# Attention and a mixture of experts on one core: a batch's routing from logits to index ahead of most of the shared expert's steps

**Trace summary.** How to read it: one execution, slowest core, us unless ns; L and a number is a source line. 1 busy time by engine, 2 the same in 40 slices (tenths; PEclk the granted TensorE clock), 3 DMA queues, 4 the chain that set the end, 5 groups by cost and what they waited for, 6 DMA issues and landing times.

```text
span 607.4 us, 8666 instructions
## 1 busy us (share of the span) xinstructions
PE 418.4 (69%) x2948; PEld 198.4 (33%) x2948; DVE 348.0 (57%) x1127; ACT 381.2 (63%) x515; POOL 373.3 (61%) x401
## 2 busy tenths in 40 slices
PE   4688899898998998998997974343056666655100
PEld 4223233333333333333332312242045545444000
DVE  5522777687686696796783565864024343443185
ACT  2799998998998998998999972013012222221046
POOL 3000003777776777767767777777708888888655
PEclk9899999999999999999999995568556675777555
DMA  3699992101000000000000000000055555533496
GB/s 91 178 224 283 234 239 86 51 23 27 13 23 10 5 22 8 3 21 6 3 20 6 2 20 2 21 1 2 1 156 83 88 90 88 87 35 36 69 308 210
DMA packets 83123, 43.64 MB, mean 72 GB/s; under 512 B 13319, under 2 KB 82707, under 8 KB 83072
## 3 DMA queue, kind: packets, MB, share of 16 engines
q1 hardware_dynamic: 61568, 36.18, 23.7%
q0 software_dynamic: 21504, 6.81, 9.8%
HBM read 21.27 MB, written 44.40 MB: 108 GB/s over the span
## 4 chain that ended last, share of the span: by engine, by line
PE 38%; ACT 25%; POOL 11%; DVE 11%; issue 10%; DMA 4%; SPq 0%; ACTq 0%; DVEq 0%; POOLq 0%
ACT large L886 16%; POOL records L490 10%; PE PV L660 9%; PE S L646 6%; PE M L798 5%; PE S L783 4%; PE M L564 3%; ACT OT L871 2%; PE PV L670 2%; PE M L552 2%; POOL sums L508 1%; ACT LR L864 1%; PE PV L792 1%; PE M L593 1%; DVE AK L1416 1%
## 5 line engine op out<-in xcount | busy, mean ns | idle before, releaser
L490 POOL DMA_INDIRECT records<-rec,index x256 | 252.3, 986 | 182.0 <-DVE index L1277 104.3
L886 ACT ACTIVATE large<-S,shift_now 128x1024 f32<-128x1024 f32 x256 | 275.3, 1124 | 22.9 <-PE S L646 22.1
L660 PE MATMUL PV<-large,V 128*9 128x512 f32 x1024 | 135.0, 599 | 0.2 <-ACT large L886 0.2
L508 POOL DMA_INDIRECT sums<-centred,target x64 | 99.2, 1550 | 34.8 <-DVE centred L1436 18.6
L646 PE MATMUL S<-LR 64*128 64x512 bf16 x512 | 98.7, 388 | 20.9 <-ACT large L886 17.8
L646 PEld LDWEIGHTS S<-LR 64*128 64x128 bf16 x512 | 24.3, 93 | 158.7 <-ACT large L886 120.9
L959 ACT ACTIVATE X<-S 128x256 f32<-128x256 f32 x16 | 6.1, 384 | 80.0 <-PE S L783 80.0
L1134 DVE COPY LR<-M 128x1024 bf16<-128x1024 bf16 x42 | 28.7, 683 | 23.5 <-PE M L564 23.5
L798 PE MATMUL M<-large,AK 128*128 128x256 f32 x64 | 29.8, 615 | 9.6 <-DVE AK L1416 9.6
L774 PE MATMUL S<-ident,X 128*128 128x128 f32 x64 | 14.9, 379 | 25.0 <-DMA X<-records 25.0
L783 PEld LDWEIGHTS S<-large,AK 128*128 128x128 f32 x128 | 30.2, 326 | 3.7 <-ACT AK L951 1.1
(11 more groups left out here) (181 smaller groups left out, 683.1 us busy)
## 6 DMA issues: line engine op xcount, KB each, us to landing
records<-blank SPq DMA_DIRECT2D x1, 6176.0 KB, 31.8
X<-records SPq DMA_DIRECT2D x16, 386.0 KB, 3.7
large<-sums SPq DMA_DIRECT2D x24, 256.0 KB, 4.4
sums<-blank SPq DMA_DIRECT2D x2, 2112.0 KB
large<-L_ffn_w_dram SPq DMA_DIRECT2D x2, 2048.0 KB, 19.2
records<-rec,index POOLq DMA_INDIRECT x256, 2.1
X<-L_attn_x_dram SPq DMA_DIRECT2D x8, 256.0 KB, 2.7
sums<-Z SPq DMA_DIRECT2D x8, 256.0 KB
```

The lines of the kernel that those rows point to most:

```text
L490: pool.indirect_dma_start(records, bass.IndirectOffsetOnAxis(ap=index[:, i * TOP + k:i * TOP + k + 1], axis=0), rec[:, i, :], None, bounds ...
L508: pool.indirect_dma_start(sums[n % SUMS], bass.IndirectOffsetOnAxis(ap=target[:, u, i:i + 1], axis=0), ye[:, u, i, :], None, bounds_check= ...
L660: mm = pe.matmul(PV[g % 2][32 * i:32 * i + VCOLS, :], V[:, 2 * c + k, QUAD * g + i, :], E[:, u % 2, i, k, :], start=c == 0 and k == 0, sto ...
L886: nc.scalar.activation(E[:, u % 2, 2 * (i // 2):2 * (i // 2) + 2, i % 2, :], S[:, 2 * (n % 2):2 * (n % 2) + 2, :], ACT.Exp, bias=shift_now ...
```

**Old kernel.**

| what | value |
|---|---|
| time, median of 3 runs | 608.01 us (607.95 to 609.85) |
| the profiled execution: its time, its span | 609.26 us, 607.4 us |
| busy: PE, DVE, ACT, POOL | 418.4, 348.0, 381.2, 373.3 us |
| POOL's 256 scatters (L490) | 252.3 us busy, 182.0 us idle before them |
| share of the chain that ended last | PE 38%, ACT 25%, POOL 11%, DVE 11%, issue 10% |

**Computes.**

```python
def _route(x_flat, gate_weight, e_bias):          # E, K, NG, TG = 64, 8, 8, 4
    scores = jax.nn.sigmoid(x_flat @ gate_weight.T)
    sfc = scores + e_bias[None, :]
    group_scores = jax.lax.top_k(sfc.reshape(T, NG, E // NG), 2)[0].sum(-1)
    _, gidx = jax.lax.top_k(group_scores, TG)
    ...
    tmp = jnp.where(smask > 0, sfc, 0.0)
    _, topk_idx = jax.lax.top_k(tmp, K)
    topk_w = jnp.take_along_axis(scores, topk_idx, axis=1)
    topk_w = topk_w / (topk_w.sum(-1, keepdims=True) + 1e-20)
    return topk_idx, topk_w * SCALE

# ffn: the first CAP = 128 tokens of each expert, in order of token
xe = jnp.zeros((E, CAP, H), x.dtype).at[sorted_e, pos].set(tok_sorted, mode='drop')
h = jax.nn.silu(jnp.einsum('ech,efh->ecf', xe, w1)) * jnp.einsum('ech,efh->ecf', xe, w3)
ye = jnp.einsum('ecf,ehf->ech', h, w2)
...
shared = jax.nn.silu(x @ shared_gate.T) * (x @ shared_up.T) @ shared_down.T
return out + shared

x = L0_attn_x
x = _layernorm(x + attention(x))                  # softmax of centred x with itself, 16 heads
x = _layernorm(x + ffn(x))
```

**Change tried.** The order of the work changes, not the work. TensorE's job xt moves from slot 5 to 4, logits from 6 to 5, pos from 12 to 10, lr2 from 9 to 8, lr3 from 11 to 9; up moves from 7 to 11, down from 9 to 13, and lr4 from 13 to 14. Some jobs change banks. ScalarE takes the exp of the logits in slot 5 and that of the gate in slot 6, where both stood in slot 6, and copies the last quad of the batch before at the end of slot 1, where it did so in the midst of slot 2. VectorE does the scores ahead of the gate's g1 and the groups right behind g1; the two steps of the shared expert's h come behind the mask and behind the index, and the sum Z behind those. The epilogue, which finishes batch 7, gets the same order.

```diff
-BANK = {"mean": 1, "lr0": 0, "lr1": 1, "xt": 0, "gate": 1, "logits": 0, "up": 0, "lr2": 1, "down": 0, "lr3": 1,
-        "most": 1, "pos": 0, "lr4": 1, "totals": 0, "lr5": 1, "lr6": 0, "lr7": 1}
-SLOT_OF = {"mean": 0, "lr0": 3, "lr1": 4, "xt": 5, "logits": 6, "gate": 6, "up": 7, "lr2": 9, "down": 9, "lr3": 11,
-           "most": 12, "pos": 12, "lr4": 13, "totals": 13, "lr5": 14, "lr6": 15, "lr7": 15}
+BANK = {"mean": 1, "lr0": 0, "lr1": 1, "xt": 0, "logits": 0, "gate": 1, "lr2": 0, "lr3": 0, "pos": 0,
+        "up": 1, "most": 1, "down": 0, "totals": 1, "lr4": 0, "lr5": 1, "lr6": 0, "lr7": 1}
+SLOT_OF = {"mean": 0, "lr0": 3, "lr1": 4, "xt": 4, "logits": 5, "gate": 6, "lr2": 8, "lr3": 9, "pos": 10,
+           "up": 11, "most": 12, "down": 13, "totals": 13, "lr4": 14, "lr5": 14, "lr6": 15, "lr7": 15}
-NORM_SLOT, X1T_SLOT, EXP_SLOT, SIGMOID_SLOT = 3, 5, 6, 7
+NORM_SLOT, X1T_SLOT, LOGITS_SLOT, GATE_SLOT, SIGMOID_SLOT = 3, 4, 5, 6, 7
-ACT_TAKES = {3: 11, 6: 15}
+ACT_TAKES = {3: 9, 6: 15}
-COPY_SLOT = {0: 7, 1: 10, 2: 14, 3: 2}
+COPY_SLOT = {0: 7, 1: 10, 2: 14, 3: 1}
-POST_JOBS = ["xt", "logits", "gate", "up", "down", "pos", "totals"]
+POST_JOBS = ["xt", "logits", "gate", "pos", "up", "down", "totals"]
...
@@ ScalarE, in a slot
                         if i % 2 == 0:
                             for g in range(QUADS - 1):
                                 if slot == COPY_SLOT[g]:
                                     copy_quad(b, g)
-                            if slot == COPY_SLOT[QUADS - 1] and phase != "first":
-                                copy_quad(b - 1, QUADS - 1)
+                        elif slot == COPY_SLOT[QUADS - 1] and phase != "first":
+                            copy_quad(b - 1, QUADS - 1)
...
-                        if slot == EXP_SLOT:
+                        if slot == LOGITS_SLOT:
                             exp_logits(phase, b, b - 1)
+                        if slot == GATE_SLOT:
                             exp_gate(phase, b, b - 1)
...
@@ VectorE
-            def post_shared_h(phase, b, p, t):
+            def post_shared_gate(phase, b, p):
                 wait(dve, act_post, act_post_at(p, "gate_sigmoid"))
                 bank, n = job(phase, b, "gate")
                 v.tensor_tensor(sg[:, :], M[bank][:, :], eg[:, :], ALU.mult).then_inc(read[bank], 1)
+
+            def post_shared_up(phase, b, p):
+                bank, n = job(phase, b, "gate")
                 wait(dve, read[bank], n + 1)
                 bank, n = job(phase, b, "up")
                 wait_next(dve, written[bank], n + 1)
...
                 if with_post:
+                    post_scores(phase, b, p, t)
                     post_shared(phase, b, p, t)
-                    post_scores(phase, b, p, t)
-                    post_shared_h(phase, b, p, t)
+                    post_groups(p, t)
                 leave(b, 0)
-                if with_post:
-                    post_groups(p, t)
                 if with_prep:
                     take_turned(phase, b, 2)
                 if with_post:
                     post_top(p, t)
-                    post_shared_out(phase, b, p)
+                    post_shared_gate(phase, b, p)
                     post_record(p, t)
+                    post_pos(phase, b, p, t)
+                    post_shared_up(phase, b, p)
                 leave(b, 1)
                 if with_prep:
                     take_most(phase, b, q)
                 if with_post:
-                    post_pos(phase, b, p, t)
+                    post_shared_out(phase, b, p)
+                    post_totals(phase, b, p)
                 if with_prep:
                     take_turned(phase, b, 4)
-                if with_post:
-                    post_totals(phase, b, p)
-                if with_prep:
                     take_turned(phase, b, 5)
                     prep_shift(phase, b, q, w.step, w.after)
                 leave(b, 2)
```

More of the change, by code:

```diff
@@ L75 @@
               + ["veps", "r2", "vr2", "corr", "rstd", "number"] + [f"x1_{i}" for i in range(4)]
-              + ["g1", "s1", "scores", "sfc", "hi4", "lo4", "hi2", "t2", "u2", "lo2", "hi1", "t1", "u1",
+              + ["s1", "scores", "g1", "sfc", "hi4", "lo4", "hi2", "t2", "u2", "lo2", "hi1", "t1", "u1",
                  "lo1", "gs", "ge", "gt", "geL", "beats", "rank", "keep", "tmp", "tmp0"]
@@ L929, in _ @@
             copy_x1T("epilogue", BATCHES)
+            exp_logits("epilogue", BATCHES, BATCHES - 1)
             exp_gate("epilogue", BATCHES, BATCHES - 1)
-            exp_logits("epilogue", BATCHES, BATCHES - 1)
             gate_sigmoid(BATCHES - 1)
@@ L1373, in _ @@
             post_x1(p, t)
+            post_scores("epilogue", BATCHES, p, t)
             post_shared("epilogue", BATCHES, p, t)
-            post_scores("epilogue", BATCHES, p, t)
-            post_shared_h("epilogue", BATCHES, p, t)
             post_groups(p, t)
             post_top(p, t)
-            post_shared_out("epilogue", BATCHES, p)
             post_record(p, t)
             post_pos("epilogue", BATCHES, p, t)
+            post_shared_gate("epilogue", BATCHES, p)
+            post_shared_up("epilogue", BATCHES, p)
+            post_shared_out("epilogue", BATCHES, p)
             post_totals("epilogue", BATCHES, p)
```

**Effect.** Change in run time: +1.4%.

The changed kernel takes 618.46 us (median of 10, 616.34 to 622.48) against 610.36 us for the kernel before (median of 10, 607.95 to 611.22): a ratio of 1.0143, 95% interval 1.0119 to 1.0168. It is 1.4% slower. The profiled execution took 620.4 us with a span of 618.2 us, 10.8 us above the span before.

A forecast was written before the change was run, and what follows sets the result against it. It took GpSimd's scatters, waiting for the index of batches 5 and 6, to set the end. 4.3 + 0.3 = 4.6 us sooner, about 4.5 off the end, less 0.5 for period noise, gave 604.0 us, range 600.0 to 608.3.

The forecast's parts named there:

- What the end hangs on: End of the kernel: GpSimd's scatters, about 41 us a batch, set it, and it moves with the index of batches 5 and 6.
- The index of batch 7: Epilogue: at 391.57 us it is needed only when batch 6's scatters end, near 398.6, so 6.9 us of room.
- How much sooner the index comes in its period: VectorE's path to the index: scores fill the wait for the gate's exp; 4.3 + 0.3 = 4.6 us sooner.
- 0.6 had been taken off: Deduction from the up to 4.9 us saved before sfc, because ScalarE's gate exp, in its own slot, may come later.
- The 0.3 us for the earlier copy of the last quad: ScalarE's copy of the departing quad, an activation earlier, gives perhaps 0.3 us.
- The step that failed: From index to end: 4.6 us sooner for all three indices alike, hence about 4.5 us off the end.
- The way to the other side: Slot 4: xt finds x1 hardly ready, 1 us stall in each of seven periods, 610.4 us; slower given 0.13.
- the two turns: Slot 14: gets two turns beside a quad's, named with the adverse case; no size given.

**Why the prediction was wrong.**

The change was forecast to bring the kernel from 608.0 to 604.0 us; it takes 618.5, against 610.4 for the kernel before in the same comparison. The main cause is that a batch's period became 2.17 us longer (43.55 to 45.72 us), six times over before the index that the end waits for.

**What the end hangs on.** The forecast said that GpSimd's scatters of batches 5 to 7 set the end, and that it moves with the index of batches 5 and 6. This held: the first scatter of batch 6 came 11.4 us later (369.01 against 357.63), and the span grew by 10.8 us. The index of batch 7 came at 404.60 us and was not needed before about 410, so it had room as forecast.

**How much sooner the index comes in its period.** Forecast 4.6 us, by letting the scores fill the wait for the gate's exp and the groups follow g1. Measured 4.4 us for batch 6 (36.0 us into its period before, 31.6 after), so this step was right. The distance from g1 (the gate's first step on VectorE) to sfc (the scores with their bias) fell from 5.50 to 0.34 us, and g1 came 0.9 us later in its period, where 0.6 had been taken off. The 0.3 us for the earlier copy of the last quad came as well: batch 6's x1, the normed tokens, was ready 12.0 us after the period's first exp before and 11.7 after.

**The step that failed** is the next one: 4.6 us sooner in the period, "hence about 4.5 off the end". It held the length of the periods fixed. A middle period grew from 43.55 to 45.72 us, and batch 6's index has six of them ahead of it: 6 times 2.17 is 13.0 us, and batch 0's period and start add 2.8 (more than 1 us of it, by estimate, with the clock of that one execution), against 4.4 saved. That is the main cause of the measured outcome. In the kernel before, GpSimd waited 2.56 us for batch 5's index, so its 41 us a batch were shorter than the period, and the loop of TensorE and ScalarE was already the one that paced the indices.

The Trainium skill, page "Perfetto Trace Analysis", section "Identifying Performance Opportunities", says to find the engine with the highest occupancy first and then the gaps on it. The trace agrees: between 280 and 321 us ScalarE was busy 39.05 us of 41 and GpSimd 29.62 us, and the loss shows as 9.3 us more idle time before ScalarE's exps (22.9 to 32.2 us over the kernel).

**The way to the other side** was named: xt, TensorE's transpose of x1, finds x1 not ready in slot 4, TensorE stalls by 1 us in each period, and the time is 610.4 us. (A slot is two of ScalarE's exps, and 16 make a batch's period; slots 4 to 11 and slots 12 to 14 each grew by 1.2 us.) The mechanism was right. TensorE waited 1.2 us there in five of six middle periods and 1.47 in the sixth, and slots 4 to 6 grew by 1.20 us. With xt one slot early in the kernel before, and nothing else, the time was 620.5 us, 9.7 us above the kernel before. Two things were wrong about it. It was given a chance of about one in eight, although the trace of the kernel before showed x1 ready at 290.82 us and the job would have been due near 289.8. And it was priced as the only loss, with the two turns (the transposes lr4 and lr5) in slot 14 named but not in the sum; slots 12 to 14 added another 1.22 us a period.

**The half in slots 4 to 11 is no single wait.** lr3 is a transpose for the next batch, and pos the multiplication that numbers each expert's tokens from VectorE's mask. With xt put back in its old slot the kernel took 618.2 us, with lr3 put back 618.1, with both 617.9: no gain beyond the measurement. Each time the next job that needs VectorE took the wait over. xt waited for x1 (1.47 us in the trace's sixth middle period); without that, lr3 waited 1.63 us for VectorE to copy lr2 from the same PSUM bank, behind the groups; without both, pos waited 0.78 us for the mask and lr3 0.51 us for pos to be read. Slots 4 to 11 sum to 22.8 to 23.0 us in all four, against 21.85 before, and VectorE wrote batch 5's mask 28.6 to 28.7 us into the period in all four. The reading that fits is a chain, the list of VectorE's steps from x1 to the mask, which the change has TensorE meet at three places, each one or two slots sooner than in the kernel before. No run made these steps themselves shorter, so the chain is inferred from the equal sums and the steady mask. When pos was put back as well, the sum fell to 21.1 us, but the kernel took 643.7 us: VectorE now reads up, the shared expert's up projection, only behind the index, so TensorE's next job in that bank (most) waited 3.32 us, and the granted clock fell to 0.50 for 3.4 or 6.8 us of each middle period besides. So with the new order of VectorE's steps a late pos costs far more than it frees, and an early pos is met by the chain.

The same page of the Trainium skill, same section, says that a gap which repeats on an engine that should be saturated can mean too little PSUM. The trace agrees for lr3 and for the job behind up: each waited not for data but for its bank, 1.63 and 3.32 us. Both kernels have the same two banks, so here it is the order of VectorE's reads that keeps a bank taken.

**The half in slots 12 to 14 is TensorE work in the wrong slots.** Slot 7 lasts 3.69 us because ScalarE has a quad's copy and the sigmoid's two steps in it beside its exps; up ran there without making it longer. With up cut to an eighth of its columns, which takes 0.7 us from the job, the kernel before stayed where it was (ratio 0.9993, interval 0.9977 to 1.0009). The changed kernel has up in slot 11, and the same cut took 2.8 us from it. lr4, moved from slot 13, which was near its floor of 2.0 us, to slot 14, which was not, costs 0.44 us a period: alone in the kernel before it made slot 14 as long as in the changed kernel (3.57 and 3.56 us) and the time 0.66% longer (0.44% to 0.87%). The 0.54 us of slot 13, where down now stands with totals, was not tried by itself, nor was a kernel with both halves repaired, nor the new order of VectorE's steps with every job of TensorE in its old slot.

**What to carry to other kernels.**

When a result is needed at the end of a pipelined loop, its place in the period counts once and the length of the period counts as often as there are periods ahead of it: here 4.4 us saved once against 2.2 us lost six times. Before moving a job, write down for each slot which engine sets its length, and put the job only where another engine does; the same 0.7 us of TensorE work was free in one slot and cost 2.8 us in all in another. And when one wait is taken away and the time stays, compare the sum over the whole stretch: a sum that stays the same in every variant, as 22.8 to 23.0 us did here, points to something behind all the waits, here a chain on another engine, and not to the wait that shows.

**What the runs showed that was not expected.**

TensorE's wait for x1 came through in full to the period, although TensorE computes chunks of scores ahead of ScalarE: a wait of about 1.08 us, made by moving xt alone one slot earlier in the kernel before, lengthened the period by 1.29 us. Most slots' lengths are also steady to a hundredth of a microsecond from batch to batch (slot 7 lasted 3.69 us in batches 1 to 7 of both kernels; slots 0, 4 and 13 vary), so means over six periods show causes that the time alone, with its half per cent of spread, would not.

The clock, too, can answer to a wait. TensorE's granted clock was 1.00 through all middle periods of both kernels, but in the variant in which TensorE stood idle for 3.32 us once a period it fell to 0.50 for 3.4 or 6.8 us of each, beginning within 1 us of the wait's end.
